# Turning rows ahead of the taps, a fourth block of partitions in the band, and two rows of one tap column moved from TensorE to VectorE

### What does this kernel compute?

```python
x = x + conv3x3(sign(groupnorm(x)), sign(weight))      # 64 -> 64 channels, padding 1
v = groupnorm(x)                                       # 32 groups, eps 1e-5
h = einsum('oc,bchw->bohw', w_in, v)                   # 64 -> 256 channels
h = irfft2(rfft2(h in patches of 8x8) * fft_params)
h = depthwise_conv3x3(h, w_dw)                         # 256 channels, padding 1
x1, x2 = split(h, 2, axis=1)                           # two halves c = 0, 1 of 128 channels
x = x + einsum('oc,bchw->bohw', w_out, gelu(x1) * x2)  # 128 -> 64 channels
```

### What was edited?

- `turn(t + 1)` (TensorE) and `keep_turned` (ScalarE) come ahead of the taps and of `multiply`, except in iterations that also have means or variances.
- `band` gets a fourth block of 32 partitions: rows of dy = 1 shifted by two columns, so that a 128 x 32 matmul of column dx = 0 also has tap 5 (the middle tap of column 2). Strips 0 to 59 have it; it takes four more copies per strip, and VectorE drops tap 5.
- In the shared strips, 0 to 41, TensorE computes column dx = 1 only for rows 0 to 5 of the 8, and VectorE adds taps 1, 4 and 7 for rows 6 and 7.
- `spread_part` moves from VectorE to ScalarE; `keep_spectrum` scales the whole bank at once and then adds the shift in place, and the next mix waits for that second part.
- At the start, TensorE has matmuls on zeros while the first loads come in, and the first convolutions go in pairs.

```diff
-A_TAPS = tuple(3 * dy + dx for dx in range(PE_COLUMNS, 3) for dy in range(3))
+FOURTH_TAP = 5
+SHARED_ROW = 6
+SHARED_STRIPS = N - CONV_LEAD - 3
+SHARED_TAPS = (1, 4, 7)
+A_TAPS = tuple(3 * dy + dx for dx in range(PE_COLUMNS, 3) for dy in range(3) if 3 * dy + dx != FOURTH_TAP)
-ORDER = "BBBBBABABA"
+SHARED_ORDER = "BBBBaBaBaBAA"
+ORDER = "BBBBABBBA"
+def shared(n):
+    return n < SHARED_STRIPS
...
+def fourth_copy(n):
+    return n < TAIL
+def band_copies(n):
+    return sum(16 if fourth_copy(m) else 12 for m in range(n % BAND_RING, n + 1, BAND_RING))
...
+            def copy_fourth(n):
+                top = PS * (n % RING) + 1
+                for g in range(4):
+                    sp.dma_start(band[3 * QUAD:4 * QUAD, n % BAND_RING, g].rearrange("p r w -> p (r w)")[:, 0:PS * (W + 2) - 2],
+                                 plane[QUAD * g:QUAD * g + QUAD, 0, top:top + PS, :].rearrange("p r w -> p (r w)")[:, 2:PS * (W + 2)]
+                                 ).then_inc(band_in[n % BAND_RING], 16)
...
                 copy_rows(n, 0)
                 copy_rows(n, 1)
+                if fourth_copy(n):
+                    copy_fourth(n)
...
-                nc.scalar.activation(dst[:, :, 0:1], bank[:, :, 0:1], ACT.Identity, bias=shift[:, b % 2:b % 2 + 1],
-                                     scale=rstd[:, b % 2:b % 2 + 1])
-                nc.scalar.activation(dst[:, :, 1:PS * PS], bank[:, :, 1:PS * PS], ACT.Identity,
+                nc.scalar.activation(dst.rearrange("p t f -> p (t f)"), side[:, :], ACT.Identity,
                                      scale=rstd[:, b % 2:b % 2 + 1]).then_inc(side_free, 1)
+                act.wait_ge(side_free, use)
+                still = dst.rearrange("p t (m f) -> p (t m) f", m=2)[:, :, 0:1]
+                nc.scalar.activation(still, still, ACT.Identity, bias=shift[:, b % 2:b % 2 + 1]).then_inc(spectrum_kept, 1)
...
+                if "step" in work and not sums_in(work):
+                    keep_turned(USES[t, "T"])
                 if "mean" in work:
                     mean_part(work["mean"])
+                if "spread_mean" in work:
+                    spread_part(work["spread_mean"], USES[t, "S0"])
...
-                if "step" in work:
+                if "step" in work and sums_in(work):
                     keep_turned(USES[t, "T"])
...
-                    pe.wait_ge(side_free, USES[n - STEP_LEAD, "D"])
+                    pe.wait_ge(spectrum_kept, n + 1)
...
                 for dx in range(columns):
+                    deep = 4 * QUAD if dx == 0 and fourth_copy(n) else 3 * QUAD
+                    there = SHARED_ROW - 4 if dx and q and shared(n) else 4
                     for g in range(4):
-                        last = nc.tensor.matmul(rows[QUAD * g:QUAD * g + QUAD], diagonals[0:3 * QUAD, 4 * dx + g, :],
-                                                band[0:3 * QUAD, n % BAND_RING, g, 4 * q:4 * q + 4, dx:dx + W],
+                        last = nc.tensor.matmul(rows[QUAD * g:QUAD * g + QUAD, 0:there], diagonals[0:deep, 4 * dx + g, :],
+                                                band[0:deep, n % BAND_RING, g, 4 * q:4 * q + there, dx:dx + W],
                                                 start=(dx == 0), stop=(dx == columns - 1))
...
+            def keep_busy(times):
+                for _ in range(times):
+                    nc.tensor.matmul(last_bank[1], zero_rows[:, 0:128], zero_rows[:, :], start=True, stop=True)
+            pe.wait_ge(zero_rows_done, 1)
+            pe.wait_ge(summed, STRIPS // 2 - 2)
+            keep_busy(5)
+            pe.wait_ge(summed, STRIPS // 2 - 1)
+            keep_busy(6)
             pe.wait_ge(average_in, 16)
             sums_mean(0, USES[-1, "M0"])
+            keep_busy(6)
...
+            def first_two(m):
+                for n in (m, m + 1):
+                    pe.wait_ge(first_x1, max(n - 3, 0))
+                    conv_pairs(first_bank[n % 4], n)
+                for n in (m, m + 1):
+                    conv_beside(first_bank[n % 4], n).then_inc(first_full, 1)
...
+                if "step" in work and not sums_in(work):
+                    turn(t + 1, USES[t, "T"])
                 if real(t - 3) and t - 3 < LAST and t != N:
                     start_taps(t - 3)
-                if "step" in work:
+                if "step" in work and sums_in(work):
                     turn(t + 1, USES[t, "T"])
```

More of the change, by code:

```diff
@@ L59, in vector_ops @@
         return [(1, tap, 0, PS) for tap in range(SEED_TAP + 1, ADDED_TAP)]
-    taps = {"A": iter(A_TAPS), "B": iter(range(SEED_TAP + 1, ADDED_TAP))}
-    return [(int(which == "B"), next(taps[which]), 0, PS) for which in ORDER]
+    taps = {"A": iter(A_TAPS), "B": iter(range(SEED_TAP + 1, ADDED_TAP)), "a": iter(SHARED_TAPS)}
+    rows = {"A": (0, PS), "B": (0, PS), "a": (SHARED_ROW, PS - SHARED_ROW)}
+    return [(int(which == "B"), next(taps[which]), *rows[which]) for which in (SHARED_ORDER if shared(n) else ORDER)]
 def count_ops():
@@ L109, in side_work, with sums_in @@
     return out
+def sums_in(work):
+    return any(name in work for name in ("mean", "spread_mean", "spread"))
 def bank_uses():
@@ L185, in preact_layers @@
         pick_sb = start_room[0:5 * PS, 2048:2048 + 128]
+        zero_rows = turned[:, :, :].rearrange("p t f -> p (t f)").bitcast(BF16)[:, 0:BANK]
         sums = [ctx.enter_context(nc.psum_tensor(f"sums{c}", [128, PS, W], F32)) for c in range(2)]
@@ L194, in preact_layers @@
         average_in = sem("average_in")
+        zero_rows_done = sem("zero_rows_done")
         conv_weights = sem("conv_weights")
@@ L218, in preact_layers @@
         rstd_done = sem("rstd_done")
+        spectrum_kept = sem("spectrum_kept")
         mixed = sem("mixed")
@@ L312, in _ @@
             for dst, src in ((pick_sb, pick), (fft_sb, fft), (w_out_sb[:, :], w_out), (w_in_sb[:, :], w_in),
-                             (w_dw_sb[:, :, :], w_dw.rearrange("(c p) t -> p c t", p=HID)), (w_band_sb[0:3 * QUAD, :], w_band),
+                             (w_dw_sb[:, :, :], w_dw.rearrange("(c p) t -> p c t", p=HID)), (w_band_sb[:, :], w_band),
                              (ident, square[:, 0, :]), (sq[:, 2:4, :], square[:, 2:4, :])):
@@ L435, in mean_part, with spread_part @@
                 nc.scalar.mul(neg_mean[:, :], group_sum[:], -1.0 / (STRIPS // 2 * CHUNK)).then_inc(centred, 1)
+            def spread_part(b, use):
+                act.wait_ge(side_full, use)
+                nc.scalar.mul(dc_shift, side[:, 0:1], -float(PS)).then_inc(shift_raw, 1)
+                nc.scalar.activation(off_mean, side[:, 0:1], ACT.Square, bias=mean_var[:, 0:1], scale=-1.0).then_inc(side_free, 1)
+                act.wait_ge(side_free, use)
+                nc.scalar.activation(own_spread, off_mean, ACT.Identity, bias=mean_var[:, 1:2]).then_inc(own_moments, 1)
             def variance_part(use):
@@ L470, in keep_spectrum @@
                     act.wait_ge(mixed, 2 * (n - 2) + 2)
-                bank = side[:, :].rearrange("p (t f) -> p t f", f=PS * PS)
-                dst = spectra[:, n % 2, :, :].rearrange("p t (m f) -> p (t m) f", m=2)
-                nc.scalar.activation(dst[:, :, 0:1], bank[:, :, 0:1], ACT.Identity, bias=shift[:, b % 2:b % 2 + 1],
-                                     scale=rstd[:, b % 2:b % 2 + 1])
-                nc.scalar.activation(dst[:, :, 1:PS * PS], bank[:, :, 1:PS * PS], ACT.Identity,
+                dst = spectra[:, n % 2, :, :]
+                nc.scalar.activation(dst.rearrange("p t f -> p (t f)"), side[:, :], ACT.Identity,
                                      scale=rstd[:, b % 2:b % 2 + 1]).then_inc(side_free, 1)
+                act.wait_ge(side_free, use)
+                still = dst.rearrange("p t (m f) -> p (t m) f", m=2)[:, :, 0:1]
+                nc.scalar.activation(still, still, ACT.Identity, bias=shift[:, b % 2:b % 2 + 1]).then_inc(spectrum_kept, 1)
             def copy_mixed(n, q):
@@ L560, in _ @@
             keep_turned(USES[-1, "T"])
+            spread_part(0, USES[-1, "S0"])
             variance_part(USES[-1, "S1"])
@@ L627, in own_var, with conv_pairs @@
                 group_mean(use, own_spread)
-            def conv(bank, m):
+            def conv_pairs(bank, m):
                 _, s = place(m)
@@ L638, in conv, with conv_beside @@
                                      start=(dx == 0), stop=False)
+            def conv_beside(bank, m):
+                row = 1 + PAIRS * place(m)[1]
                 for dx in range(3):
@@ L690, in pe_taps @@
                 if q == 0:
-                    pe.wait_ge(band_in[n % BAND_RING], 192 * (n // BAND_RING + 1))
+                    pe.wait_ge(band_in[n % BAND_RING], 16 * band_copies(n))
                 for dx in range(columns):
+                    deep = 4 * QUAD if dx == 0 and fourth_copy(n) else 3 * QUAD
+                    there = SHARED_ROW - 4 if dx and q and shared(n) else 4
                     for g in range(4):
```

(37 more changed lines are left out.)

### What does the profiler show before the change?

How to read it: one execution, slowest core, us unless ns; L and a number is a source line. 1 busy time by engine, 2 the same in 40 slices (tenths; PEclk the granted TensorE clock), 3 DMA queues, 4 the chain that set the end, 5 groups by cost and what they waited for, 6 DMA issues and landing times.

```text
span 970.6 us, 18335 instructions; the slowest of 8 cores (968.0 to 970.6 us)
## 1 busy us (share of the span) xinstructions
PE 914.1 (94%) x6814; PEld 530.1 (55%) x6814; DVE 846.3 (87%) x753; ACT 704.1 (73%) x1018; POOL 722.7 (74%) x379
## 2 busy tenths in 40 slices
PE   0889999999999999999999999999999999999975
PEld 0246655565565556555555655555556666666531
DVE  0563999998989999999999999999999999999975
ACT  3736778778777887877777777777777777777642
POOL 0002689888888988888888889888888888888852
PEclk9999999999999999999999999999999999999997
DMA  9909568777777878676676667555666666666743
GB/s 199 221 3 192 124 152 188 169 170 166 164 160 170 191 167 179 138 170 149 141 160 149 147 144 166 131 126 130 148 137 149 146 146 152 141 158 135 158 102 85
DMA packets 123836, 146.20 MB, mean 151 GB/s; under 512 B 16532, under 2 KB 99044, under 8 KB 123748
## 3 DMA queue, kind: packets, MB, share of 16 engines
q1 hardware_dynamic: 123748, 145.04, 67.7%
HBM read 25.96 MB, written 16.78 MB: 44 GB/s over the span
## 4 chain that ended last, share of the span: by engine, by line
PE 38%; POOL 34%; issue 13%; SPq 5%; DVE 4%; ACT 3%; DMA 2%; POOLq 0%; ACTq 0%; DVEq 0%
POOL filtered L372 14%; PE fresh L684 10%; PE sums L694 9%; POOL gate L385 8%; POOL second L379 8%; PE mixed_h L674 5%; PE side L719 3%; DVE sums L853 2%; SPq L287 2%; POOL X L389 2%; PE side L659 2%; PE side L641 2%; POOL X L393 2%; PE side L637 2%; SPq L306 2%
## 5 line engine op out<-in xcount | busy, mean ns | idle before, releaser
L853 DVE SCALAR_TENSOR_TENSOR sums<-plane,w_dw_sb,sums 128x1024 f32<-128x1024 f32 (+1 forms) x510 | 631.7, 1273 | 64.7 <-ACT sums L515 55.2
L684 PEld LDWEIGHTS fresh<-sq,filtered 128*128 128x128 f32 x2048 | 248.6, 191 | 103.6 <-ACT plane L493 54.8
L684 PE MATMUL fresh<-sq,filtered 128*128 128x128 f32 x2048 | 295.6, 287 | 8.0 <-ACT plane L493 8.0
L372 POOL TENSOR_TENSOR filtered<-copied_h,gains 128x1024 f32<-128x1024 f32 x122 | 289.3, 2372 | 4.6 <-PE fresh L684 2.9
L694 PE MATMUL sums<-band,diagonals 96*32 96x512 f32 x2064 | 234.5, 595 | 4.7 <-DVE gate L853 2.6
L493 ACT COPY plane<-fresh 128x512 f32<-128x512 f32 x256 | 150.8, 589 | 47.5 <-PE fresh L684 39.8
L389 POOL TENSOR_TENSOR X<-projected,X 128x512 f32<-128x512 f32 x63 | 80.7, 1282 | 132.9 <-ACT projected L542 132.9
L385 POOL TENSOR_TENSOR gate<-second,gate 128x1024 f32<-128x1024 f32 x63 | 149.2, 2369 | 12.6 <-ACT gate L527 3.2
L379 POOL TENSOR_TENSOR second<-product,second 128x1024 f32<-128x1024 f32 x63 | 150.7, 2392 | 0.0
L674 PE MATMUL mixed_h<-w_in_sb,spectra 64*128 64x256 f32 x1024 | 145.2, 402 | 0.9 <-DVE filtered L828 0.9
L482 ACT COPY copied_h<-mixed_h 128x1024 f32<-128x1024 f32 x122 | 122.5, 1004 | 22.6 <-PE mixed_h L674 22.6
(11 more groups left out here) (82 smaller groups left out, 689.0 us busy)
## 6 DMA issues: line engine op xcount, KB each, us to landing
band<-plane SPq DMA_DIRECT2D x768, 130.0 KB, 2.4
X<-in_x SPq DMA_DIRECT2D x64, 256.0 KB, 5.5
result<-X SPq DMA_DIRECT2D x126, 128.0 KB, 2.5
stat_x<-in_x SPq DMA_DIRECT2D x32, 256.0 KB, 6.0
filtered<-in_w SPq DMA_DIRECT2D x1, 288.0 KB, 6.2
result<-X SPq DMA_DIRECT2D x4, 64.0 KB, 2.1
sq<-in_square SPq DMA_DIRECT2D x2, 64.0 KB, 6.5
w_in_sb<-in_w_in SPq DMA_DIRECT2D x1, 128.0 KB
```

Of the source, the lines that this page charges most:

```text
L372: nc.gpsimd.tensor_tensor(filtered[:, u % UNITS, :, :], copied_h[:, u % 2, :, :], gains[:, :].unsqueeze(1).broadcast_to([128, 4, 2 * HID]) ...
L684: last = nc.tensor.matmul(fresh[:, r, :], filtered[:, u % UNITS, 2 * (r % 2) + r // 2, HID * c:HID * c + HID], to_pixels, start=True, stop ...
L853: nc.vector.scalar_tensor_tensor(out=goes, in0=window(n, c, tap, row, rows), scalar=w_dw_sb[:, c, tap:tap + 1], in1=there, op0=ALU.mult, o ...
```

### How long did it take before?

| | |
|---|---|
| time, median of 3 runs | 971.91 us (971.65 to 972.82) |
| time of the profiled execution | 972.4 us |
| its span, slowest core (core 2) | 970.6 us (cores: 968.0 to 970.6) |
| mean granted clock of TensorE | 0.990 to 0.992 of full speed |
| busy: TensorE / VectorE / ScalarE / GpSimd | 914.1 / 846.3 / 704.1 / 722.7 us |
| chain that ended last | PE 38%, POOL 34%, issue 13%, SP queue 5%, DVE 4%, ACT 3%, DMA 2% |
| copies into `band` | 768, 130.0 KB each, 2.4 us from issue to landing (median) |
| DMA in all | 146.20 MB, 151 GB/s; queue q1 67.7% of 16 engines |

### Faster or slower?

The edit saved 0.64% of the run time.

The changed kernel takes 965.7 us (median of 20 runs) against 972.2 us before: ratio 0.9936, 95% interval 0.9918 to 0.9954. It is faster by 6 us; I had forecast 17. In some executions one die or both show a lower clock and take longer; the ratios leave these out. The profiled execution has a span of 965.4 us on its slowest core, but the cores now differ by 13 us (952.1 to 965.4), where before they lay within 3 us (968.0 to 970.6), and the mean granted clock is 0.980 to 0.989 instead of 0.990 to 0.992.

The account below looks back on a forecast made before the run. TensorE was taken as the limit in the steady stages, 99.8 us busy in 100. Terms: -19 (taps), -1 (late strips), +3 (copies), 0 (start) = -17, about 955 us; range 945 to 971.

Parts of the forecast that it names:

- Less work on TensorE: Strips with the convolution beside them: an eighth of the 3.57 us of taps removed, 0.45 us in each of 42 strips, 19 us.
- The late strips: The 18 later strips: VectorE sheds a whole operation but TensorE's work stays, so a gain of 0 to 2 us.
- The turn in front: The turn moved ahead of the taps, together with the moved small operations: under 1 us.
- The start: Kernel start: warm clock and paired convolutions win about 2 us, four more copies ahead of the first taps cost as much.
- The copies: Four more band copies per strip: issuing queue busy 26.6 of 27.2 us, DMA above 0.9, both fit; later landings cost 3 us.
- My strongest counter-case: First stage: issuing queue falls behind, each of 42 strips waits 0.4 us for bands, about 989 us; slower given 0.16.

### Why the forecast had the direction right and the size wrong

The change made the kernel faster by 6 us, 972.2 to 965.7; I had forecast 17, to 955. The main cause of the shortfall: four more copies per strip on a queue where, in every second strip of the first part, the last four copies had at most a microsecond to spare. Without these copies, and all else as changed, the kernel takes 937.2 us. So the rest of the change is worth about 35 us, and the copies give 28 of them back. I had put the gains at 20 us and the copies at 3: both too small, and that the time still came inside the stated 945 to 971 us is luck, as the two errors partly cancel.

- **Less work on TensorE: right.** An eighth of the taps in 42 strips was to save 0.45 us each, 19 us. The taps went from 3.57 to 3.15 us, 0.42 x 42 = 18 us. The fourth block of partitions cost TensorE nothing, and VectorE kept up (95.4 us busy of 100 from 500 to 600 us), though its three small operations took 0.48 us each and not the 0.35 I gave them.
- **The late strips: too low.** I gave 0 to 2 us, since TensorE's work stays there. They went from 12.6 to 12.3 us, and strips 45 to 63 together from 229.6 to 223.6 us. The taps take as long as ever there (3.58 us); what went is idle time between the pieces. Putting the turn back behind the taps took about half of it away again; whether the rest is the single scaling of the spectrum or VectorE's dropped operation was not tried.
- **The turn in front, under 1 us: missed.** Putting it back behind the taps, in the kernel with the loads reordered, cost 11 us. I had read the chain as without gaps and TensorE as 99.8 busy of 100, but busy time counts a matmul to its end, and the pauses of 0.06 and 0.09 us are hidden in it. They show only when the distance of two starts is set against the same piece elsewhere: pixels to taps 1.08 us, pixels to other work 0.99. A further 0.08 us or so ahead of the projection is gone, and stays gone when the turn is put back; by the diff that leaves the single scaling of the spectrum that frees the bank earlier, which wasn't tried alone.
- **The start, zero: near.** I had set a gain of 2 us against four more copies ahead of the first taps. The first spectrum comes 2.5 us earlier on core 5 and 3.9 us earlier on core 3 than the 60.8 us of before's slowest core, but the first strip with taps takes 14.6 to 17.9 us instead of 13.6 to 13.9. Taken core by core, strip 4 begins 0.3 to 2.7 us earlier.
- **The copies, 3 us: the step that failed.** I summed the queue's work (26.6 of 27.2 us) and the DMA engines' share (over 0.9) and found that both just fit. Both did: from 500 to 600 us the share is 0.90 and no strip waits. What I left out is position. In every second iteration, for strips 8 to 24, the last four rows of a band stand behind 4 loads of 256 KB. They landed 6.2 us after their issue, much as before (5.8), but the four extra issues, 0.6 us each, had pushed that issue from 8.8 to 5.8 us ahead of their use, and TensorE waited 3.7 us. The queue's work I had read from 400 to 428 us, where the loads of the statistics rows have ended (in the kernel before the last go out at 377.5 us): two strips have 30 issues there and not 32, and the stretch that went wrong wasn't in what I read.
- **Two runs make this more than a reading.** With the extra copies cut to an eighth of their bytes the time stayed at 964.1 us, the DMA share down to 0.75: their bytes are not it. With the loads of the statistics rows cut to an eighth, with as many issues, it fell to 942 us, and the rows landed after 3.2 us. The late issue and the load ahead of it are both needed. The order alone, loads behind the rows instead of ahead, gave 948.3 us and landings of 2.7 us. Of the remaining 11 us above the kernel without copies the trace shows the place, the next iteration, where the last rows were issued late again and landed after 4.0 to 5.6 us; whether by the number of issues or by the bytes is open.
- **The wait costs more than itself.** After 3.70 us idle TensorE was granted 0.50 of its clock, and its taps took 5.83 us instead of 3.15. Band waits between 100 and 450 us sum to 14 us on core 3 and 20 us on core 5, but from strip 4 to 45 these cores are 17 and 29 us slower than in the kernel without the extra copies.
- **My strongest counter-case was half of it.** I had the queue not keeping up, so that each of 42 strips waits 0.4 us, 989 us in all. It was the right queue, but only every second strip from 8 to 24 waited, and by up to 3.7 us on the slowest core.

The Trainium skill, "DMA: Bandwidth & Descriptors", section "Queues, rings and completion order", says that one issuing engine's copies share a row of rings on the DMA engines, and that each engine consumes the descriptors of a ring in order. By that, a small copy issued behind a megabyte of loads starts behind it. The traces agree: 6.2 us behind four whole loads, 3.2 with two of the four cut to an eighth, 2.7 with no load right ahead.

### What carries over to other kernels?

Before adding transfers to a queue, don't only sum its issues and bytes: for the transfer that a busy engine waits for, take the issue time plus the landing time, see what stands ahead of it, and compare with the start of its user. A list of waits that shows next to nothing can hide a slack of under a microsecond. Read these rows in the stretch where most transfers meet, not in a calmer one. Put the transfers that are needed soonest ahead of prefetches that have iterations to spare; here that exchange of two lines in the program of the queue was worth 17 us, nearly three times the whole change.

### What did the runs show of the hardware?

- A copy of 130 KB into `band` landed 2.7 us after its issue with no load right ahead, and 6.2 us behind four loads of 256 KB, at 0.6 us of queue time either way. With no load right ahead but a full queue of copies behind loads it was 4.0 to 5.6 us.
- TensorE's clock fell after band waits that look alike: after 2.22 us of idle time (in the kernel with thin extra copies) the taps took 4.91 us, after 2.19 us (in the one with the loads reordered) 3.22 us. In other strips 1.88 us of idle time was followed by a granted clock of 0.62 (thin extra copies, core 6), and 3.06 us by 1.00 (the changed kernel, core 6). So waits of this length may or may not cost the clock. The cores' band waits between 100 and 450 us differ by 6 us (14.2 to 20.4), their spans by 13 us; the core with the least waits is also the one with the highest clock (0.989).
- A 128 x 32 matmul of 512 columns took no longer than a 96 x 32 one: in the late strips 3.58 us of taps against 3.57.
